# Turned dense inputs copied by ScalarE, and two layer norms' variances from ScalarE's sums of squares

### What does this kernel compute?

```python
def _layernorm(x, axis=-1, eps=1e-05):
    m = jnp.mean(x, axis=axis, keepdims=True)
    v = jnp.var(x, axis=axis, keepdims=True)
    return (x - m) / jnp.sqrt(v + eps)
...
x = _layernorm(x + _L0_gnn_ref(...))   # hypergraph convolutions, prelu
x = _layernorm(x + _L1_gnn_ref(...))   # attention, 8 heads
x = _layernorm(x + _L2_gnn_ref(...))   # attention, 4 heads
x = _layernorm(x + _L3_gnn_ref(...))   # attention, 4 heads; ends as below
...
        out = jax.nn.relu(out)
        norm = jnp.sqrt(jnp.sum(out * out, axis=-1, keepdims=True))
        out = out / jnp.maximum(norm, 1e-12)
        return out
```

### What does the change do?

The copies of the turned inputs (`xt`) go from VectorE to ScalarE. In the dense chain's last norm and in the link stream's last pass, VectorE no longer takes `bn_stats` of the sum `u`: ScalarE's relu, now one instruction for each block of 128 rows, also sums its rows; since the addend is the output of a layer norm, with mean zero, the sum's mean is known from that sum and the scale. A small VectorE operation makes the negative mean, and ScalarE sums squares about it (`squ`, `sqv`), from which a small VectorE operation makes the variance (in `sums`, and `sv`). The planner gets the new parts and lengths, and so makes a new order for every engine. The core of the diff:

```diff
-            add(("V", "xt", d), 0.68, [("T", f"x{c}", d), ("T", "w21", d - 2), ("V", "yb", d - 2)], h=c)
+            add(("S", "xt", d), 0.58, [("T", f"x{c}", d), ("T", "w21", d - 2), ("V", "yb", d - 2)], h=c)
...
-        add(("V", "bn", t), 1.6, [("V", "ud", t - 4), ("V", "mo", t - 1), ready])
...
-            add(("S", "rl", d), 0.63, [("V", f"hd{c}", d)], h=c)
+            add(("S", "rl", d), 1.2, [("V", f"hd{c}", d)], h=c)
...
-        add(("V", "ud", d), 1.5, [("V", "ratio", d + 4), ("S", "rl0", d), ("S", "rl1", d), ("S", "sqn", d)])
+        add(("V", "ud", d), 2.1, [("V", "ratio", d + 4), ("S", "rl0", d), ("S", "rl1", d), ("S", "sqn", d)])
+        add(("S", "squ", d), 2.36, [("V", "ud", d)])
...
-                put(("S", "rlu", q), 1.06, here("Vmerge"))
+                put(("S", "rlu", q), 2.4, here("Vmerge") + [("V", "u", q - 2)] * (i >= 2))
...
-                put(("V", "u", q), 1.95, here("Grn", "Yxo"))
-                put(("V", "st", q), 2.9, here("Vu") + [("V", "sh", q - 2)] * (i >= 2))
-                put(("G", "rs", q), 1.05, here("Vst") + [("S", "norm", q - 2)] * (i >= 2))
+                put(("V", "u", q), 2.1, here("Grn", "Yxo") + [("S", "sqv", q - 2)] * (i >= 2))
+                put(("S", "sqv", q), 2.36, here("Vu") + [("V", "sv", q - 2)] * (i >= 2))
+                put(("V", "sv", q), 0.2, here("Ssqv") + [("V", "sh", q - 2)] * (i >= 2))
+                put(("G", "rs", q), 1.05, here("Vsv") + [("S", "norm", q - 2)] * (i >= 2))
...
+        def square_sums(eng, name, d, src, slot_, scale, shift=None):
 
             if sq_no[name, d] > 1:
                 eng.wait_ge(at("d_sq"), sq_no[name, d] - 1)
             for k in range(K):
-                i = S.activation(squares[:, k, :], src[:, k, :], ACT.Square, scale=scale, accum_out=d_acc[:, slot_, k:k + 1])
+                bias = shift[:, k:k + 1] if shift is not None else 0.0
+                i = S.activation(squares[:, k, :], src[:, k, :], ACT.Square, bias=bias, scale=scale, accum_out=d_acc[:, slot_, k:k + 1])
             i.then_inc(at("d_sq"), 1)
...
-            if name[:2] == "rx":
+            if name[:2] == "xt":
+                if d >= 2:
+                    eng.wait_ge(at("t_fill"), fill_no["w21", d - 2] + 1)
+                    eng.wait_ge(at("d_yb"), 2 * (d - 1))
+                turned(eng, f"x{h}", d, xt[:, d % 2, h, :])
...
-                S.activation(hd[:, d % 3, 2 * h:2 * h + 2, :], hd[:, d % 3, 2 * h:2 * h + 2, :], ACT.Relu).then_inc(at("d_rl"), 1)
+                if d >= 3:
+                    eng.wait_ge(at("d_ud"), d - 2)
+                for k in (2 * h, 2 * h + 1):
+                    i = S.activation(hd[:, d % 3, k, :], hd[:, d % 3, k, :], ACT.Relu, accum_out=d_sum[:, d % 3, k:k + 1])
+                i.then_inc(at("d_rl"), 1)
...
+            elif name == "squ":
+                eng.wait_ge(at("d_ud"), d + 1)
+                square_sums(eng, name, d, hd[:, d % 3], 3, 1.0 / 16, d_nm[:, d % 2])
...
-                S.activation(res_of(q), res_of(q), ACT.Relu).then_inc(at("g_relu"), 1)
+                if i >= 2:
+                    eng.wait_ge(at("g_u"), i - 1)
+                for k in range(K):
+                    m = S.activation(res_of(q)[:, k, :], res_of(q)[:, k, :], ACT.Relu, accum_out=l_sv[:, par, 0, k:k + 1])
+                m.then_inc(at("g_relu"), 1)
...
+            elif name == "sqv":
+                eng.wait_ge(at("g_u"), i + 1)
+                if i >= 2:
+                    eng.wait_ge(at("g_sv"), i - 1)
+                for k in range(K):
+                    m = S.activation(rec[:, par, k * FEAT:(k + 1) * FEAT], res_of(q)[:, k, :], ACT.Square, bias=l_sv[:, par, 1, k:k + 1], scale=1.0 / 16,
+                                     accum_out=l_sv[:, par, 2, k:k + 1])
+                m.then_inc(at("g_sqv"), 1)
...
-                V.tensor_copy(xt[:, d % 2, h, :], filled_bank(eng, f"x{h}", d)).then_inc(at("v_out"), 1)
...
+                V.scalar_tensor_tensor(d_nm[:, d % 2, :], d_sum[:, d % 3, :], -1.0 / (16 * FEAT), d_ra[:, d % 2, :], ALU.mult, ALU.mult)
...
+                V.tensor_tensor(d_v[:, t % 2, 4 * K:5 * K], d_acc[:, 3, :], d_eps[:, (t + 1) % 2, :], ALU.add)
...
-            elif name == "bn":
-                if t >= 0:
-                    eng.wait_ge(at("d_h"), 3 * (t + 1))
-                if 0 <= t - 4 < nd:
-                    eng.wait_ge(at("d_ud"), t - 3)
-                    for k in range(K):
-                        V.bn_stats(d_bn[:, 1, k, :], hd[:, (t - 4) % 3, k, :])
...
+            elif name == "sv":
+                eng.wait_ge(at("g_sqv"), i + 1)
+                if ln_of(q) >= 2:
+                    eng.wait_ge(at("l_sh"), ln_of(q) - 1)
+                V.tensor_scalar(l_mo[:, par, 5, :], l_sv[:, par, 2, :], EPS, None, ALU.add).then_inc(at("g_sv"), 1)
...
+                V.scalar_tensor_tensor(l_sv[:, par, 1, :], l_sv[:, par, 0, :], -1.0 / (16 * FEAT), l_ss[:, par, 2, :], ALU.mult, ALU.mult)
```

More of the change, by code:

```diff
@@ L137, in dense_parts @@
 def dense_parts(plan, nd):
-    late = {"x": -0.6, "xt": -0.6, "w1": 0.0, "rx": 0.1, "h": 0.1, "w2": 0.2, "nr": 0.0, "yb": 0.0, "bn": 0.0, "mo": 0.0, "root": -0.5, "ratio": -0.4, "sums": -0.5,
+    late = {"x": -0.6, "xt": -0.6, "w1": 0.0, "rx": 0.1, "h": 0.1, "w2": 0.2, "nr": 0.0, "yb": 0.0, "mo": 0.0, "root": -0.5, "ratio": -0.4, "sums": -0.5,
             "y1r": 0.5, "bny": 0.5, "l1": 1.0, "t2": 1.0, "sq2": 1.5, "t2t": 1.5, "l2": 2.0, "t3": 2.0, "sq3": 2.5, "t3t": 2.5, "l3": 3.0, "hd": 3.0,
-            "rl": 3.0, "sqn": 3.0, "ud": 4.0, "ln": 5.0, "dst": 5.0, "xin": 0.0}
+            "rl": 3.0, "sqn": 3.0, "ud": 4.0, "squ": 4.0, "ln": 5.0, "dst": 5.0, "xin": 0.0}
     def add(part, length, after=(), h=None, **more):
@@ L151, in dense_parts @@
     for t in range(-1, nd + 5):
-        add(("V", "sums", t), 0.35, [("S", "sq2", t - 2), ("S", "sq3", t - 3), ("S", "sqn", t - 4), ("S", "root", t - 2),
+        add(("V", "sums", t), 0.5, [("S", "sq2", t - 2), ("S", "sq3", t - 3), ("S", "sqn", t - 4), ("S", "squ", t - 5), ("S", "root", t - 2),
                                     ("V", "t31", t - 4), ("V", "hd1", t - 5), ("V", "ratio", t - 2), ready])
@@ L155, in dense_parts @@
         add(("V", "ratio", t), 1.4, [("S", "root", t), ("V", "ud", t - 6), ("V", "mo", t - 1), ("S", "ln", t - 7)])
-        add(("V", "bn", t), 1.6, [("V", "ud", t - 4), ("V", "mo", t - 1), ready])
-        add(("V", "mo", t), 1.0, [("V", "bn", t), ("V", "bny1", t), ("V", "ratio", t), ("V", "t21", t - 2)])
+        add(("V", "mo", t), 1.0, [("V", "bny1", t), ("V", "ratio", t), ("V", "t21", t - 2)])
     for d in range(nd):
@@ L161, in dense_parts @@
         for c in range(2):
-            add(("T", "x", d), 0.6, [("Y", "xin", d), ready], h=c, bank="ring", emptied=[("V", f"xt{c}", d)])
-            add(("V", "xt", d), 0.68, [("T", f"x{c}", d), ("T", "w21", d - 2), ("V", "yb", d - 2)], h=c)
-            add(("T", "w1", d), 1.85, [("V", "xt0", d), ("V", "xt1", d)], h=c, bank="ring", emptied=[("S", f"rx{c}", d), ("V", f"h{c}", d)])
+            add(("T", "x", d), 0.6, [("Y", "xin", d), ready], h=c, bank="ring", emptied=[("S", f"xt{c}", d)])
+            add(("S", "xt", d), 0.58, [("T", f"x{c}", d), ("T", "w21", d - 2), ("V", "yb", d - 2)], h=c)
+            add(("T", "w1", d), 1.85, [("S", "xt0", d), ("S", "xt1", d)], h=c, bank="ring", emptied=[("S", f"rx{c}", d), ("V", f"h{c}", d)])
             add(("S", "rx", d), 0.68, [("T", f"w1{c}", d), ("T", "w21", d - 2)], h=c)
@@ L564, in build_program @@
         squares = sb("squares", [P, K, FEAT])
-        d_bn = sb("d_bn", [P, 2, K, 6])
-        d_mo = sb("d_mo", [P, 2 * K, 5])
-        d_acc = sb("d_acc", [P, 3, K])
+        d_bn = sb("d_bn", [P, K, 6])
+        d_mo = sb("d_mo", [P, K, 5])
+        d_acc = sb("d_acc", [P, 4, K])
+        d_sum = sb("d_sum", [P, 3, K])
+        d_nm = sb("d_nm", [P, 2, K])
         d_v, d_i, d_rr, d_r = (sb(t, [P, 2, 5 * K]) for t in ("d_v", "d_i", "d_rr", "d_r"))
@@ L575, in build_program @@
         d_sh = sb("d_sh", [P, 2, K])
-        d_eps = sb("d_eps", [P, 2, 2 * K])
+        d_eps = sb("d_eps", [P, 2, K])
         d_sd = sb("d_sd", [P, 2, K])
@@ L689, in build_program @@
         l_ss = sb("l_ss", [P, 2, 4, K])
+        l_sv = sb("l_sv", [P, 2, 3, K])
         ring_banks = (0, 1, 2, 5, 6, 7)
@@ L704, in build_program @@
         fills = [(counted[e], ev_no[n, q]) for _, (e, n, q) in filled["ring"]]
-        sq_no = {part: no + 1 for no, part in enumerate(part for part in order["S"] if part[0] in ("sq2", "sq3", "sqn"))}
+        sq_no = {part: no + 1 for no, part in enumerate(part for part in order["S"] if part[0] in ("sq2", "sq3", "sqn", "squ"))}
         dense_names = {"x0", "x1", "w10", "w11", "w20", "w21", "y1r0", "y1r1", "bny0", "bny1", "l10", "l11", "l20", "l21", "l30", "l31", "t2t0", "t2t1", "t3t0", "t3t1",
-                       "xt0", "xt1", "rx0", "rx1", "h0", "h1", "nr0", "nr1", "yb0", "yb1", "yb", "bn", "mo", "sums", "root", "ratio", "t20", "t21", "t30", "t31",
```

(50 more changed lines are left out.)

### What does the profiler show before the change?

One profiled execution on the slowest core, in us unless ns is written; L12 is line 12 of the kernel. 1 busy time (PEld: TensorE's weight loads), 2 busy tenths in 40 slices (PEclk: granted clock), 3 DMA queues, 4 the chain that ended last, 5 costly groups with the idle time before them and its releaser, 6 DMA issues. The chain is left out here.

```text
span 6911.3 us, 96972 instructions
## 1 busy us (share of the span) xinstructions
PE 5602.5 (81%) x26448; PEld 4202.3 (61%) x26448; DVE 4879.5 (71%) x13078; ACT 3219.5 (47%) x8729; POOL 2973.3 (43%) x2581
## 2 busy tenths in 40 slices
PE   2888899999999888898888878888888888554544
PEld 1666667777776666676666666666766666433332
DVE  7566665555666788888778777776766667677776
ACT  0466665555777544554434333444444444322222
POOL 1777762222343545554444444432222222355554
PEclk6999999999999999999988878889999998655555
DMA  1355563333565544443333333323333332233332
GB/s 46 125 182 188 190 203 125 121 127 117 185 215 194 185 152 173 171 171 142 132 120 133 126 124 123 126 98 104 121 122 119 117 115 96 72 106 108 104 108 72
DMA packets 362728, 925.87 MB, mean 134 GB/s; under 512 B 66872, under 2 KB 140715, under 8 KB 362198
## 3 DMA queue, kind: packets, MB, share of 16 engines
q1 hardware_dynamic: 271078, 702.73, 29.0%
q0 software_dynamic: 91120, 216.96, 10.5%
HBM read 568.39 MB, written 361.72 MB: 135 GB/s over the span
## 5 line engine op out<-in xcount | busy, mean ns | idle before, releaser
L2106 POOL DMA_INDIRECT got<-tab,end_i x600 | 661.8, 1103 | 875.7 <-PE psum L1093 710.3
L2106 POOL DMA_INDIRECT got<-hop,end_i x600 | 623.3, 1039 | 964.7 <-PE psum L986 666.7
L1093 PE MATMUL psum<-got,sf 128*128 128x264 f32 (+2 forms) x1200 | 476.7, 488 | 484.8 <-DVE got L1852 414.0
L1093 PEld LDWEIGHTS psum<-got,sf 128*128 128x128 f32 x1200 | 242.2, 243 | 611.2 <-DVE got L1852 474.5
L986 PE MATMUL psum<-got,sf 128*128 128x256 f32 x1600 | 507.2, 400 | 77.0 <-ACT got L1227 64.2
L1265 ACT ACTIVATE res<-res,l_mo 128x256 f32<-128x256 f32 x600 | 310.9, 589 | 484.9 <-DVE l_mo L1754 484.2
L1227 ACT COPY got<-psum 1x256 f32<-1x256 f32 x796 | 282.3, 355 | 446.0 <-PE psum L986 381.8
L986 PEld LDWEIGHTS psum<-got,sf 128*128 128x128 f32 x1600 | 291.4, 196 | 231.1 <-issue 115.5
L908 PE MATMUL psum<-xt,w 128*128 128x512 f32 x784 | 375.7, 608 | 67.4 <-DVE xt L1616 64.0
L895 PE MATMUL psum<-wd,y1t 128*128 128x256 f32 x1568 | 394.2, 397 | 37.8 <-DVE h_t L1620 36.6
L895 PE MATMUL psum<-wd,t2t 128*128 128x256 f32 x1568 | 393.3, 396 | 22.4 <-DVE xt L1616 16.9
(11 more groups left out here) (403 smaller groups left out, 15141.2 us busy)
## 6 DMA issues: line engine op xcount, KB each, us to landing
own<-hop SPq DMA_DIRECT2D x150, 512.0 KB
x_t<-res SPq DMA_DIRECT2D x150, 512.0 KB, 2.7
xo<-x_t SPq DMA_DIRECT2D x150, 512.0 KB
hop<-res SPq DMA_DIRECT2D x100, 512.0 KB, 3.9
x_in<-in_x SPq DMA_DIRECT2D x98, 512.0 KB, 3.3
out<-hd SPq DMA_DIRECT2D x98, 512.0 KB, 3.8
tab<-tab SPq DMA_DIRECT2D x50, 536.0 KB, 2.7
own<-tab SPq DMA_DIRECT2D x50, 536.0 KB
```

The costliest lines, as they stand in the source:

```text
L1093: T.matmul(bank(3 + k % 2)[:, 0:g.ext], sf_[:, k * P:(k + 1) * P], got_of(q)[:, k * g.width:k * g.width + g.ext], start=True, stop=True).t ...
L2106: eng.indirect_dma_start(out=dst, out_offset=None, in_=table, in_offset=bass.IndirectOffsetOnAxis(ap=idx, axis=0), bounds_check=rows_ - 1, ...
```

### What were the times without the change?

| what | value |
|---|---|
| time, median of 3 runs (lowest to highest) | 6910.82 us (6904.31 to 6912.82) |
| profiled execution: its time, its span | 6913.78 us, 6911.3 us |
| TensorE (PE) busy | 5602.5 us, 81% of the span |
| VectorE (DVE) busy | 4879.5 us, 71% |
| ScalarE (ACT) busy | 3219.5 us, 47% |
| GpSimd (POOL) busy | 2973.3 us, 43% |
| granted TensorE clock, mean | 0.858 |

### What was predicted before the run?

With dense tiles TensorE was taken as busiest; in the last pass, the aggregation chain alternating between VectorE and TensorE. From 6911 us, 75 (last pass) and 60 (dense) came off: 6776, predicted as 6775 us, range 6655 to 6880.

### Did it help?

The kernel now needs 4.2% less time.

The changed kernel takes 6619.47 us, median of 8 runs (6604.12 to 6629.89), against 6911.10 us for the kernel before (6904.31 to 6915.98, 8 runs). The ratio is 0.9579, 95% interval 0.9569 to 0.9589: 292 us less, more than twice the 135 us that were forecast.

A forecast was written before the change was run, and what follows sets the result against it.

The forecast's parts named there:

- The statistics' 2.14 us: Last pass: statistics between aggregation steps leave the path, 0.35 us returns; net 1.8 us times 50 tiles, 90 us, counted 75.
- the room that was claimed: Last pass: ScalarE's extra 3.7 us per tile fits into its idle time, 222 busy of 800 us.
- VectorE gives off 240 us net in the dense stream: Dense chain, 98 tiles: VectorE loses 136.8 us of statistics and 130.1 us of copies, less some 30 us of small operations.
- ScalarE gets 450 us more there: Dense chain: ScalarE gains roughly 4.6 us per tile from two copies, more squares and the relu cut in four.
- TensorE has to do the same work: Dense chain: only part of the 240 us can come back, where TensorE waits for VectorE; counted 60 us.
- The strongest way to the other side: ScalarE's longer list delays hop copies and dense chain, some 120 us against 75: about 6955 us; chance of slower 0.08.

### Why was the prediction wrong?

The forecast was 6775 us, 75 us of it from the last pass and 60 us from the dense stream, with a range from 6655 to 6880. The direction was right; 6619 us lies below the range. Of the measured 292 us, 72 came from the last pass's statistics, nearly as forecast. The other 220 belong to the changes in the dense stream (all nodes, in 98 tiles, as if none had a link) and to the parts together, where 60 were forecast. The largest single cause of the gain that the runs show, and the main cause of the miss, is the order: from the changed lengths the planner made another list for every engine. With the lists made for the copies on ScalarE, but the copies still on VectorE, the kernel took 94 us less than before, with no engine relieved. What makes up the remainder of the 220 us is less clear: with most of the removed work put back on VectorE (316 of 351 us), the changed kernel took 6802.6 us, which is 183 us more than without that work and still 111 us less than before.

- *The statistics' 2.14 us stand in the path of every tile of the last pass, and 75 us of them come back.* Right. With this part alone the kernel took 6841.4 us against 6913.7, 72 us less, and a tile of the last pass 18.3 us in place of 19.9. When statistics were put back there, the gain was gone: 20.1 us for a tile. ScalarE had the room that was claimed: 358 us busy of 800 after the change, with 139 us more in 50 tiles, 2.8 us for each where 3.7 were estimated.
- *VectorE gives off 240 us net in the dense stream.* Right: its busy time fell by 110 us with the copies alone moved and by 126 us with the dense norm alone changed, 236 us together. *ScalarE gets 450 us more there.* Too much: it got 88 us with the copies alone and 234 us with the norm alone.
- *TensorE has to do the same work, so only part of those 240 us comes back, where TensorE waits for VectorE: 60 us.* This is the step that failed. The dense stream's part of the gain was 220 us (292 - 72). The step priced an engine that does less in an unchanged order. But the lengths and dependencies in the diff feed a planner, and every engine got another list. With the copies left on VectorE, and only the order changed to that planned with them on ScalarE, the kernel took 6821.9 us, 94 us less than before, with no engine relieved. With the copies on ScalarE but the old order it took 6934.1 us, 19 us more than before; with both it took 6784.5 us, 129 us less. So the copies' gain did not hang on the price of a copy: a term for the order was missing, put at nothing, and by itself it is larger than the 60 us.
- *Where it shows.* Before, the last of the seven passes over the linked nodes (pass 6) began with 5 dense tiles left over. With the copies' order alone 1.5 are left, the last pass takes 67 us less, and passes 0 to 3, with 70 dense tiles in them in place of 67, take 28 us more. In the changed kernel 1 is left, and the last pass takes 152 us less, 72 of them its own. The changed kernel also has TensorE idle 143 us in the fifth pass (pass 4) where it idled 223; with the copies' order alone it idles 200, so the order of the copies does not account for most of that.
- *The strongest way to the other side: ScalarE's longer list holds back the first layer's hops and the dense chain, about 6955 us.* It did not happen with the new order. With the old order, in which ScalarE's list has the copies put in between, the kernel is 19 us slower although VectorE has 113 us less to do; that is the one sign of such a cost, and that ScalarE's list is its cause was not shown.

What stays open: why the new order lets the dense stream get ahead, since it is another list on every engine at once; how the 39 us that the dense norm gave by itself, and the 52 us that appear only with the parts together, divide between order and work; and how much another order of equal work would differ, since for the copies one new order only was tried against that of before. The work put back is also not the work taken out: it stands at other places, the copy has 440 of 512 columns, and passes 0 to 3 took 63 us longer with it than before. So the 111 us are the share without VectorE's relief only to within such differences, and they hold ScalarE's copies and the changed dependencies beside the order.

### What carries over to other kernels?

Where a program plans its own order from estimated lengths, a change of lengths or engines is two changes, work and order, and the order's share can be the larger: here, for the move of the copies, 94 of 129 us, with no engine relieved. The two can be told apart by planning with the one assignment and running the other. That a gain equals the work removed (129 us with 130 us of copies taken off VectorE) shows nothing about its cause: with the old order kept, the same move cost 19 us.

### What did the runs show of the hardware?

- A squares instruction of ScalarE over 128x256 elements took 403 to 405 ns on the average with a constant bias and 495 ns with one bias for each row. The Trainium skill, ScalarE: Activation LUTs, section "What ACT_TABLE_LOAD costs", gives about 93 ns for each such pointer operand; the trace's 90 to 92 ns agree. For the 392 squares of the dense norm this is some 36 us of ScalarE.
- The same copy of 128x512 elements from PSUM took 680 ns on VectorE and 578 ns on ScalarE.
- In the last pass the granted clock is 0.51 before and 0.50 after, the lower of TensorE's two levels (1.2 GHz), although TensorE's busy time there rose from 390 to 441 us of 800; a pair of aggregation matmuls took 1.23 us on both sides. In the passes with dense tiles, where TensorE idles less than before, the granted clock rose slightly, from 0.83 to 0.85 in pass 4 and from 0.92 to 0.94 in pass 5.
